# A first attention whose score products are issued in two halves, with products for maxima ahead of, between and behind them

## The diff under test

PE's fills of a step are split into thirds where they were split into halves, and the scores of the next step are issued half by half, with the second third of the fills between the halves. With three fills the order goes from "fill, both halves, fill, fill, values" to "fill, half, fill, half, fill, values"; with four from "fill, fill, both halves, fill, fill, values" to "fill, half, fill, half, fill, fill, values". Waits, operands and the work of the other engines stay.

```diff
-                def wscore(T):
+                def wscore(T, halves):
...
-                    for half in range(2):
+                    for half in halves:
                         k = 2 * T + half
                         if k >= 2:
                             pe.wait_ge(wexp, k - 1)
...
-                wscore(0)
+                wscore(0, (0, 1))
...
-                        middle = (start + end) // 2
-                        for e in range(start, middle):
+                        more = WT * n + t + 1 < WT * UNITS
+                        parts = [start + (end - start) * i // 3 for i in range(4)]
+                        for e in range(parts[0], parts[1]):
                             fill(e)
-                        if WT * n + t + 1 < WT * UNITS:
-                            wscore(WT * n + t + 1)
-                        for e in range(middle, end):
+                        if more:
+                            wscore(WT * n + t + 1, (0,))
+                        for e in range(parts[1], parts[2]):
+                            fill(e)
+                        if more:
+                            wscore(WT * n + t + 1, (1,))
+                        for e in range(parts[2], parts[3]):
                             fill(e)
                         wvalues(WT * n + t)
```

## The computation

```python
def _L0_xattn_ref(x_q, x_k, x_v, mask, Wq, bq, Wk, bk, Wv, bv):
    q = _heads(x_q @ Wq.T + bq)                  # 1024 queries, 16 heads, width 8
    k = _heads(x_k @ Wk.T + bk)                  # 6404 keys
    v = _heads(x_v @ Wv.T + bv)
    scores = jnp.einsum('bhqw,bhkw->bhqk', q, k) / np.sqrt(W)
    scores = scores - 10000.0 * (1.0 - mask[:, None, None, :])
    p = jax.nn.softmax(scores, axis=-1)
    h = jnp.einsum('bhqk,bhkw->bhqw', p, v)

x = x + _L0_xattn_ref(_layernorm(x), ctx_1024, ctx_1024, mask, ...)
x = x + _L0_ffn_ref(...)
x = x + _L1_xattn_ref(...)
x = x + _L1_ffn_ref(...)
```

## Where the time went without the edit

| what | value |
|---|---|
| median time | 2062.62 us |
| profiled execution, its time | 2058.7 us |
| profiled execution, its span | 2056.4 us |
| PE / DVE / ACT busy in the span | 1843.0 / 1791.5 / 1628.3 us |
| stage of the change, 110 to 400 us: PE / DVE / ACT busy | 250.81 / 243.30 / 181.91 us of 290.00 |
| granted clock of PE in 250 to 350 us | 1.00 |

### One profiled run, no edit

How to read it: one execution, slowest core, us unless ns; L and a number is a source line. 1 busy time by engine, 2 the same in 40 slices (tenths; PEclk the granted TensorE clock), 3 DMA queues, 4 the chain that set the end, 5 groups by cost and what they waited for, 6 DMA issues and landing times.

```text
span 2056.4 us, 62891 instructions
## 1 busy us (share of the span) xinstructions
PE 1843.0 (90%) x28767; PEld 1095.6 (53%) x28767; DVE 1791.5 (87%) x1815; ACT 1628.3 (79%) x1683; POOL 34.2 (2%) x51
## 2 busy tenths in 40 slices
PE   2778888858879999999999999999999999999986
PEld 1312222225546666666666666666666666666663
DVE  7988888556789999999989999998999999999955
ACT  2846666746669899898989999898999888999960
POOL 1300000000000000000000000000000000000000
PEclk8889999979989999999999999999999999999997
DMA  5000000021000000000000000000000000000000
GB/s 160 1 1 1 1 1 1 1 50 28 20 23 3 2 3 2 3 2 3 3 2 3 3 2 3 2 3 3 3 3 2 2 3 2 3 2 3 3 2 11
DMA packets 12553, 18.79 MB, mean 9 GB/s; under 512 B 5362, under 2 KB 10004, under 8 KB 12156
## 3 DMA queue, kind: packets, MB, share of 16 engines
q1 hardware_dynamic: 11736, 13.89, 2.3%
q10 hardware_dynamic: 548, 0.83, 0.1%
HBM read 14.19 MB, written 0.52 MB: 7 GB/s over the span
## 4 chain that ended last, share of the span: by engine, by line
PE 61%; DVE 23%; ACT 10%; issue 4%; DMA 1%; ACTq 0%; POOL 0%; POOLq 0%; DVEq 0%
PE S L1179 20%; PE A L1196 9%; PE A L1200 7%; PE A L1198 7%; PE A L917 4%; DVE probs L1400 4%; PE A L953 4%; DVE xhat L1736 4%; DVE arena L1733 4%; ACT arena L802 3%; ACT arena L807 3%; DVE arena L1716 2%; DVE arena L1728 2%; PE S L1103 1%; PE A L1153 1%
## 5 line engine op out<-in xcount | busy, mean ns | idle before, releaser
L1179 PE MATMUL S<-arena 64*128 64x512 f16 x4896 | 600.9, 378 | 2.4 <-DVE arena L1716 1.4
L1733 DVE SCALAR_TENSOR_TENSOR arena<-arena 128x2048 f16<-128x2048 f32 x204 | 467.6, 2292 | 79.0 <-ACT arena L807 79.0
L1196 PEld LDWEIGHTS A<-arena 128*128 128x128 bf16 x4896 | 443.0, 98 | 140.5 <-issue 89.6
L1196 PE MATMUL A<-arena 128*128 128x65 f16 x4896 | 479.5, 193 | 10.0 <-DVE xhat L1736 6.4
L1198 PE MATMUL A<-arena 128*128 128x64 f16 x4896 | 476.7, 192 | 0.0
L802 ACT ACTIVATE arena<-S 128x1024 f32<-128x1024 f32 x408 | 396.2, 1024 | 92.7 <-PE S L1179 92.6
L1198 PEld LDWEIGHTS A<-arena 128*128 128x128 bf16 x4896 | 447.7, 98 | 0.0
L807 ACT ACTIVATE arena<-arena 128x2048 f32<-128x2048 f32 x204 | 390.1, 1912 | 6.5
L1179 PEld LDWEIGHTS S<-arena 64*128 64x128 f16 x4896 | 200.5, 94 | 268.3 <-issue 44.5
L1200 PE MATMUL A<-arena 128*128 128x65 f16 x3264 | 317.1, 194 | 0.0
L1200 PE MATMUL A<-arena,xhat 128*128 128x65 f16 x3264 | 317.0, 194 | 0.0
(11 more groups left out here) (239 smaller groups left out, 2400.8 us busy)
## 6 DMA issues: line engine op xcount, KB each, us to landing
arena<-in_ctx_t SPq DMA_DIRECT2D x1, 3328.0 KB, 14.9
arena<-in_ew SPq DMA_DIRECT2D x16, 193.0 KB, 2.4
arena<-in_w SPq DMA_DIRECT2D x1, 1024.0 KB, 8.5
probs<-in_w ACTq DMA_DIRECT2D x1, 576.0 KB, 4.3
xres<-in_x SPq DMA_DIRECT2D x1, 512.0 KB, 6.0
arena<-in_w SPq DMA_DIRECT2D x1, 512.0 KB, 8.8
arena<-in_wo SPq DMA_DIRECT2D x1, 512.0 KB, 3.5
arena<-in_we SPq DMA_DIRECT2D x1, 512.0 KB, 4.4
```

The source lines that it names most:

```text
L1179: last = nc.tensor.matmul(S4[:, 2 * half + a, :], k[rows, keys], q[rows, p % 2, n], start=(i == 0), stop=(i == 2))
L1196: nc.tensor.matmul(o, p_hi, v1[:, t, a, D1:VW], start=(t == 0 and q % 3 == 0 and a == 0), stop=False, skip_group_check=True)
L1733: nc.vector.scalar_tensor_tensor(out=plow1[g % 2], in0=w, scalar=EXP_LO, in1=hi, op0=ALU.max, op1=ALU.subtract).then_inc(low_done, 1)
```

## Measured

| what | before | after |
|---|---|---|
| median time | 2061.22 us (5 runs) | 2071.78 us (5 runs, 2070.85 to 2073.79) |
| profiled execution, its span | 2056.4 us | 2068.8 us |
| stretch from the first product of the values to the last of them | 300.83 us | 312.92 us |

What follows compares the result with a forecast made beforehand. PE and DVE were taken to bind each other through the two slots. A loss of 1.25 us in each of 7 units, 8.8 us, less up to 1.0 us of saved ACT wait, gave 2070 us, range 2060.5 to 2076.

Steps and rivals of the forecast that it cites:

- Scores that reach ACT earlier shorten nothing.: In the changed stretch PE waits for ACT before scores only 1.0 us, so earlier scores by themselves save no time.
- A pair of score matmuls costs hardly less than four, estimated at 0.28 us.: In PE's scores, a pair alone takes 0.28 us, so a step's scores go from 0.33 to 0.56 us.
- A step of three that begins narrow grows by 0.23 us.: Three fills, narrow slot first: all PE work between two values products is on the chain, growing about 0.23 us.
- one change of kind: On PE, switching from one kind of matmul to another was said to cost about 0.09 us.
- A step of four that begins narrow has 0.15 us of slack and loses 0.13 us.: Four fills, narrow first: first half precedes the wide fill DVE needs; some 0.15 us slack goes, about 0.13 us lost.
- The two rows named for it: DVE began the narrow slot at 258.53, needing the wide fill 0.59 us later; PE had finished that fill at 258.79.
- Steps that begin wide lose nothing.: Steps starting with the wide slot have a reduction of 1.02 us to hide the split in and lose nothing.
- 8.8 us lost in all, up to 1.0 us given back by a shorter wait for ACT.: Over 7 units with fills, 0.92 + 0.33 = 1.25 us each, 8.8 us; the saved ACT wait returns up to 1.0 us.

## Review

### Why the prediction was right

The kernel was forecast to go from 2062.62 to 2070 us, 7.4 us up, and went from 2061.22 to 2071.78 us, 10.56 us up. **The main cause: four score matmuls, which run side by side, hold PE 0.33 us; split into two pairs they hold it 0.32 us each, 0.64 us in all, and in steps of three fills that begin with the narrow slot all of PE's work is on the chain, so that each of them grows from 2.32 to 2.66 us.** With the split kept only in these 27 steps, the kernel was 8.95 us slower than before (2069.70 against 2060.75 us; interval 6 to 13 us). The smaller cause is the place of the first half: in steps of four that begin narrow it stands ahead of the wide fill that DVE needs next. With undivided scores put there, the kernel was 3.35 us slower (2063.75 against 2060.40 us; interval 1 to 5 us). With the split kept only in steps that begin with the wide slot, it took 2060.66 against 2060.40 us: no loss that can be told from noise.

- *Scores that reach ACT earlier shorten nothing.* Right: ACT is not what the steps wait for. With both halves of the scores issued late, behind two thirds of the fills, the kernel took 2059.16 against 2060.40 us.
- *A pair of score matmuls costs hardly less than four, estimated at 0.28 us.* Right in kind, low in size: 0.32 us. The records of the four matmuls lay on top of each other, and a union of 0.40 us for four of 0.385 us each already said that a pair saves almost nothing.
- *A step of three that begins narrow grows by 0.23 us.* The mechanism was right and the term too small: its median went from 2.32 to 2.66 us, 0.34 us. The bill, by the chain of waits: with undivided scores on only two strips of rows, two matmuls to a strip, the step's median was 2.45 us, so the lost side by side is 0.21 us (0.33 to 0.54 us), of which some 0.07 us disappear in a wait that PE had anyway. The remaining 0.21 us up to 2.66 come with a fill standing between the pairs: two pairs take 0.64 us where the four in a row on shared strips took 0.54 us, and the three fill matmuls 0.74 us (0.46 + 0.28) where they took 0.64 us. The prediction had put one change of kind into the price of a pair, but not that the fills beside it get longer too.
- *A step of four that begins narrow has 0.15 us of slack and loses 0.13 us.* It lost 0.28 us (3.42 to 3.70 us). What failed here was the slack. The two rows named for it give 0.33 us (258.53 + 0.59 - 258.79), by which nothing would have been lost; how 0.15 us came of them was not said. The rows were misread too: the start of the scores behind the wide fill was taken as the moment at which DVE could have the wide fill's result. By the chain, DVE begins a wide reduction 0.49 us after the start of a wide fill's 0.47 us of PE. Counted so, PE delivered at 258.98 us what DVE wanted at 259.04 us (258.53 plus a narrow reduction, 1.53 less 1.02 us): 0.06 us of slack, and 0.32 - 0.06 = 0.26 us of loss. That the place does it, and not the split, was shown with undivided scores behind the first third of the fills: these steps had a median of 3.71 us.
- *Steps that begin wide lose nothing.* Right: medians of 3.10 and 3.42 us before and after.
- *8.8 us lost in all, up to 1.0 us given back by a shorter wait for ACT.* The counts of steps were right, and both prices were too small. Leaving out the one step in which PE's granted clock had fallen to 1.2 GHz, the narrow steps of three lost 9.1 us, where 4 steps a unit at 0.23 us had made 6.4; the narrow steps of four lost 4.3 us, where 2.3 had been reckoned. The saved wait for ACT is worth 0.3 us (2.5 to 2.2 us). What kept the sum near the forecast was partly luck: the steps of four that begin wide and hold transposes (four small matmuls in place of a fill) gave 1.7 us back, which the forecast did not have, and the kernel before ran 1.4 us faster in its five runs than in the first three. These 1.7 us came as well when only the narrow steps of three were split, and not when only the steps that begin wide were; why transposes behind a split step of three cost less stays open.

### What to carry to other kernels

Here four matmuls on separate strips of rows held PE 0.33 us and two held it 0.32 us; before interleaving such a group with other work, price each part of it as if it were the whole group. Where two engines hand two buffers back and forth, write down for each order of the buffers what lies on the chain between two fixed points: here the same split was free in half of the steps and cost some 0.3 us a step in the others. Slack is to be read at the moment when the receiver can start, not when the sender has turned to its next instruction.

### What the runs showed of the hardware that was not expected

Going back and forth between score matmuls on 32 rows and fills on 128 rows costs PE time of its own: a second change in each direction added about 0.21 us to a step (2.45 us with four score matmuls in a row on shared strips, 2.66 us with two pairs and a wide fill between them), 0.10 us in the scores and 0.10 us in the fills. The Trainium skill says in TensorEngine Tiling (Array Packing), Tiling Modes, that a change of the tiling mode drains TensorE while tiles of one mode work in parallel. These traces agree with both: four matmuls of 512 columns on four strips take 0.33 us, two on two strips 0.32 us, four on two strips 0.54 us, and each further change has a price. No run here shows that the price is a drain and nothing else.

A fall of the granted clock to its lower level for about 3 us (0.54 and 0.53 in these stretches) went with one step longer by 1.5 us in the kernel before (3.78 against 2.32 us) and one longer by 1.2 us in the kernel after (4.33 against 3.10 us), at different places. Sums over steps that are compared between two executions have to be freed of such steps first.
